# Register loads one step ahead and single accumulations in a graph-attention kernel on one core

## The edit

VectorE's register loads move: the slots (`places`) and the count of gathers (`need`) of step n + 1 are loaded behind the product and the weighing of step n, and the block numbers of step n + 1 behind the last accumulation of step n. The four accumulations, which stood two before the product, one before the weighing and one before the reduction, stand one behind the sums, one behind the product, one behind the weighing and one behind the reduction; a step that starts a batch holds its rescaling in the place of the first. TensorE's loads for its edge terms and queries move likewise: those for step n + 2 stand behind the queries of step n + 1 and behind the aggregation.

```diff
--- before.py
+++ after.py
@@ -885,8 +885,9 @@
 
             def draining_step(n):
 
-                blocks = blocks_of(EngineType.DVE, dve, n - LAG - 1)
+                blocks = seen["blocks"]
                 weigh(n)
+                load_blocks(n + 1)
                 if starts_batch(n):
                     rescale(n, blocks)
                 for i in range(GI):
@@ -894,13 +895,26 @@
                     if i < 3:
                         softmax(n, i)
 
+            seen = {"blocks": None, "places": None, "need": None}
+
+            def load_places(n):
+                if live(n):
+                    seen["places"] = numbers(EngineType.DVE, dve, n, 2 * GI, 3 * GI, 0, TR - 1)
+
+            def load_need(n):
+                if live(n):
+                    dve.wait_ge(rec_in[n // GB % BR], 16 * (n // GB // BR + 1))
+                    seen["need"] = V.value_load(rec[0:1, n // GB % BR, n % GB, GI:GI + 1], min_val=KNOWN + 1, max_val=NTG + KNOWN + GI)
+
+            def load_blocks(n):
+                if live(n - LAG - 1):
+                    seen["blocks"] = blocks_of(EngineType.DVE, dve, n - LAG - 1)
+
             def step(n):
                 j = n // GB
                 here = live(n)
-                blocks = blocks_of(EngineType.DVE, dve, n - LAG - 1) if live(n - LAG - 1) else None
+                blocks, places, need = seen["blocks"], seen["places"], seen["need"]
                 if here:
-                    places = numbers(EngineType.DVE, dve, n, 2 * GI, 3 * GI, 0, TR - 1)
-                    need = V.value_load(rec[0:1, j % BR, n % GB, GI:GI + 1], min_val=KNOWN + 1, max_val=NTG + KNOWN + GI)
                     dve.wait_ge(e_ps, n + 1)
                     wait(dve, alpha_done, n - 1)
                     wait(dve, wv_last, n - VR + 1)
@@ -918,19 +932,20 @@
                 add_item(n, 0 - late, blocks)
                 if late:
                     rescale(n, blocks)
-                add_item(n, 1 - 2 * late, blocks)
                 softmax(n, 0)
                 if here:
                     dve.wait_ge(q_ps, n + 1)
                     dve.wait_ge(v_done, n + 1)
                     V.tensor_tensor(keys[:, n % 2, :, :, 0:C], keys[:, n % 2, :, :, 0:C],
                                     p_qd[:].rearrange("e (i h c) -> e i h c", i=GI, h=H), ALU.mult).then_inc(prod_done, 1)
-                add_item(n, 2 - 2 * late, blocks)
+                load_places(n + 1)
+                add_item(n, 1 - late, blocks)
                 weigh(n)
+                load_need(n + 1)
+                add_item(n, 2 - late, blocks)
+                softmax(n, 1)
                 if late:
-                    add_item(n, 1, blocks)
-                softmax(n, 1)
-                add_item(n, 3 - late, blocks)
+                    add_item(n, 2, blocks)
                 if here:
                     dve.wait_ge(prod_done, n + 1)
                     if n % GB == 0:
@@ -939,11 +954,13 @@
                     t0 = GI * (n % GB)
                     V.tensor_reduce(alpha[:, j % 2, :, t0:t0 + GI].rearrange("e h i -> e i h"),
                                     keys[:, n % 2, :, :, 0:C], axis=AX.X, op=ALU.add).then_inc(alpha_done, 1)
-                if late:
-                    add_item(n, 3, blocks)
+                add_item(n, 3, blocks)
+                load_blocks(n + 1)
                 softmax(n, 2)
 
             dve.wait_ge(setup, 9)
+            load_places(0)
+            load_need(0)
             part = -(-NB // (LAG - 1))
             for n in range(NG + LAG + 1):
 
@@ -1061,7 +1078,7 @@
 
                 if not live(n):
                     return
-                tiles = numbers(EngineType.PE, pe, n, GI + 1, 2 * GI, 0, GI - 1)
+                tiles = seen["tiles"]
                 pe.wait_ge(at_sb, n + 1)
                 wait(pe, v_done, n)
                 T.matmul(p_e[:, 0:D], at[:], we4[:, 0, :], start=True, stop=True)
@@ -1070,11 +1087,21 @@
                                     start=True, stop=True)
                 last.then_inc(e_ps, 1)
 
+            seen = {"tiles": None, "blocks": None}
+
+            def load_tiles(n):
+                if live(n):
+                    seen["tiles"] = numbers(EngineType.PE, pe, n, GI + 1, 2 * GI, 0, GI - 1)
+
+            def load_blocks(n):
+                if live(n):
+                    seen["blocks"] = blocks_of(EngineType.PE, pe, n)
+
             def queries(n):
 
                 if not live(n):
                     return
-                blocks = blocks_of(EngineType.PE, pe, n)
+                blocks = seen["blocks"]
                 pe.wait_ge(st_sb, n + 1)
                 wait(pe, prod_done, n)
                 for i in range(GI):
@@ -1153,14 +1180,20 @@
                 else:
                     softmax(n, 1)
                     queries(n + 1)
+                    load_tiles(n + 2)
                     sums(n)
+                    load_blocks(n + 2)
                 softmax(n, 2)
 
             pe.wait_ge(setup, 8)
             pe.wait_ge(we_in, 16 * GI)
+            load_tiles(0)
+            load_blocks(0)
             transposes(0)
             edge_terms(0)
             queries(0)
+            load_tiles(1)
+            load_blocks(1)
             for n in range(NG + LAG + 1):
                 step(n)
 
```

## The computation

```python
h = relu(layernorm(x))
q, k, v = h @ Wq + bq, h @ Wk + bk, h @ Wv + bv        # per node, 4 heads x 32
e  = edge_attr @ We                                    # per edge
kj, vj = k[src] + e, v[src] + e
alpha = einsum('ehc,ehc->eh', q[dst], kj) / sqrt(32)
ex    = exp(alpha - segment_max(alpha, dst)[dst])
alpha = ex / (segment_sum(ex, dst)[dst] + 1e-16)
agg   = segment_sum(vj * alpha[:, :, None], dst)
out   = agg + h @ Wskip + bskip
y     = x + out + gelu(gelu(out @ W1 + b1) @ W2 + b2)
```

## Baseline

| | before |
|---|---|
| time, median of 3 | 2431.54 us (2431.27 to 2431.63) |
| profiled execution: its time | 2429.75 us |
| profiled execution: span | 2428.0 us |
| VectorE busy | 1984.1 us (82%) |
| TensorE busy, matmuls | 1911.3 us (79%) |
| ScalarE busy | 1649.2 us (68%) |
| GpSimd busy | 1573.8 us (65%) |
| granted TensorE clock, mean | 0.979 |

### One profiled run, no edit

One profiled execution on the slowest core, in us unless ns is written; L12 is line 12 of the kernel. 1 busy time (PEld: TensorE's weight loads), 2 busy tenths in 40 slices (PEclk: granted clock), 3 DMA queues, 4 the chain that ended last, 5 costly groups with the idle time before them and its releaser, 6 DMA issues. The chain is left out here.

```text
span 2428.0 us, 64204 instructions
## 1 busy us (share of the span) xinstructions
PE 1911.3 (79%) x14040; PEld 1574.0 (65%) x14040; DVE 1984.1 (82%) x5692; ACT 1649.2 (68%) x5236; POOL 1573.8 (65%) x1652
## 2 busy tenths in 40 slices
PE   6867777877887777777777777877777777887779
PEld 2346666666776666666666666666666666666644
DVE  7858888888888888888888888888888888888866
ACT  4546776777777767676777777777677777776636
POOL 4237777766767666676666776767767766677314
PEclk9989999999999999999999999999999999999979
DMA  8856444444444444444444444444444444444228
GB/s 214 242 171 182 121 118 122 118 113 112 117 110 116 108 113 113 105 117 113 109 112 111 115 115 110 116 110 115 112 111 115 112 115 112 111 112 114 62 76 244
DMA packets 406228, 299.31 MB, mean 123 GB/s; under 512 B 266444, under 2 KB 354374, under 8 KB 405744
## 3 DMA queue, kind: packets, MB, share of 16 engines
q0 software_dynamic: 76912, 211.15, 30.6%
q1 hardware_dynamic: 328960, 84.17, 15.6%
HBM read 265.21 MB, written 33.65 MB: 123 GB/s over the span
## 5 line engine op out<-in xcount | busy, mean ns | idle before, releaser
L785 POOL DMA_INDIRECT tkv<-kv_rows,sidx x1564 | 1491.8, 954 | 630.2 <-issue 485.3
L911 DVE TENSOR_TENSOR sums<-tkv,p_e 128x256 f32<-128x256 f32 x1664 | 588.6, 416 | 302.4 <-DMA tkv<-kv_rows,sidx 165.8
L1081 PE MATMUL p_qd<-qt,st 128*128 x3328 | 490.7, 292 | 78.2 <-DVE sums L926 77.0
L970 ACT ACTIVATE onehot<-iota_f,ndl 128x128 f32<-128x128 f32 x1664 | 526.4, 389 | 9.3 <-DMA ndl<-item_nodes 9.2
L811 DVE TENSOR_TENSOR acc<-acc,p_ag 128x132 f32 x1640 | 463.1, 282 | 65.3 <-DVE acc L811 13.6
L1081 PEld LDWEIGHTS p_qd<-qt,st 128*128 128x128 f32 x3328 | 414.8, 195 | 151.3 <-issue 146.8
L1067 PE MATMUL p_e<-we,at 128*128 128x128 f32 x832 | 193.6, 315 | 358.5 <-DVE sums L911 358.2
L1104 PE MATMUL p_ag<-wv,onehot 128*128 128x132 f32 x3280 | 458.6, 281 | 21.0 <-DVE acc L811 14.9
L1104 PEld LDWEIGHTS p_ag<-wv,onehot 128*128 128x128 f32 x3280 | 411.8, 193 | 33.2 <-DVE acc L811 25.2
L1067 PEld LDWEIGHTS p_e<-we,at 128*128 128x128 f32 x832 | 125.0, 189 | 444.9 <-issue 256.6
L998 ACT ACTIVATE wv<-sums,ex 128x33 f32<-128x33 f32 x1664 | 394.6, 313 | 11.0 <-issue 11.0
(11 more groups left out here) (168 smaller groups left out, 1294.6 us busy)
## 6 DMA issues: line engine op xcount, KB each, us to landing
tkv<-kv_rows,sidx POOLq DMA_INDIRECT x1564
araw<-in_edge_attr_dram SPq DMA_DIRECT2D x384, 64.0 KB
kv_rows<-nodes SPq DMA_DIRECT2D x13, 896.0 KB, 4.4
skip<-skip_rows SPq DMA_DIRECT2D x24, 256.0 KB, 3.3
x<-in_x_dram SPq DMA_DIRECT2D x24, 256.0 KB, 3.6
out_dram<-res SPq DMA_DIRECT2D x24, 256.0 KB, 2.6
skip_rows<-nodes SPq DMA_DIRECT2D x13, 448.0 KB, 5.5
xs<-in_x_dram SPq DMA_DIRECT2D x29, 128.0 KB, 3.3
```

The source lines that it names most:

```text
L785: nc.gpsimd.indirect_dma_start(out=tkv[:, t % TR, :], out_offset=None, in_=kv_dram, in_offset=bass.IndirectOffsetOnAxis(ap=sidx[:, j % SR, ...
L911: last = V.tensor_tensor(sums[:, k:v + 1:v - k, i, :, 0:C], tkv[:, bass.ds(places[i], 1), :].rearrange("e a (t h c) -> e (a t) h c", t=2, ...
L970: last = S.activation(onehot[:, slot, i, :], iota_f[:], ACT.Square, bias=ndl[:, j % 2, t:t + 1])
L1081: last = T.matmul(p_qd[:, i * P:(i + 1) * P], st[:, i, :], qt[:, bass.ds(blocks[i], 1), :].rearrange("p a d -> p (a d)"), start=True, stop ...
```

## Measured

Faster: a run takes 5.6% less time than it did.

| | before | after |
|---|---|---|
| time, median | 2431.40 us (2430.41 to 2431.63) | 2294.12 us (2291.43 to 2295.51) |
| ratio, 95% interval | 1 | 0.9435 (0.9418 to 0.9451) |
| span of the profiled execution | 2428.0 us | 2289.6 us |
| VectorE busy | 1984.1 us | 1975.7 us |
| GpSimd busy | 1573.8 us | 1613.5 us |

The account below looks back on a forecast made before the run. VectorE's savings, about 0.65 us a step or 265 us over 408 full steps, were taken as capped by GpSimd's 145 us of waiting (2,431.5 - 145 = 2,287 us). Four fifths, 115 us, gave 2,316 us, range 2,283 to 2,372.

Parts of the forecast that it names:

- That GpSimd would become the pace: Long middle stage: with VectorE the quicker, GpSimd's gathers set the time, with only 145 us of other waiting to lose.
- That the loads would hide beside long operations: VectorE's step: place and count loads run beside product and weighing; 0.3 us of idle time stay, some 0.4 us go.
- the rival to this: Mid-step loads don't overlap product and weighing, holding up weighing and TensorE's aggregation: about 2,450 us; chance of slower 0.03.
- The estimate of 0.4 us a step: Idle time before VectorE's first edge sum of a step: some 0.4 us go by moving its register loads.
- That splitting the accumulations would give 0.26 us a step: VectorE's step: a pair takes 0.72 us as the second accumulation waits for the first; splitting it gives 0.26 us.
- That TensorE's loads add nothing: TensorE's register loads lie in its slack, so moving them adds nothing of its own.
- The cap: GpSimd's gathers: at most 145 us of waiting, chiefly for free slots, can go, giving 2,287 us; four fifths, 115 us, taken.

## Looking back

### Why the prediction was right, and where a term of it was not

The forecast was 2,316 us with a range from 2,283 to 2,372; 2,294 us were measured. The main cause of the gain is the move of VectorE's register loads. With that move alone the kernel took 2273.0 us against 2430.9, 158 us less, and more than the whole change gave.

*That GpSimd would become the pace.* Right. Of the gathers' idle time 145 us before was not their own issue gap, and 2.4 us after. A run in which only the gathers became shorter, because the weighing read a constant from PSUM in place of the softmax weights from SBUF, shows it directly: 49 us less of gather time, VectorE's busy time unchanged, 48 us less of kernel time.

*That the loads would hide beside long operations.* Right: the load of the slots hides entirely behind the product, and the rival to this, loads in mid-step that hold up the step, shows only as 0.15 us of idle time behind the weighing. The estimate of 0.4 us a step, 163 us over 408 steps, is near the 158 us that the move alone gave, but that is in part luck: that run too was at GpSimd's pace (gathers 1505.9 us busy, with 6.7 us of other waits than their gap), and VectorE still waited 85.0 us for gathers in it, so that what the move takes from VectorE is more than the kernel's gain shows.

*That splitting the accumulations would give 0.26 us a step.* This term is wrong in size and in sign. The split alone made the kernel slower, 2451.2 against 2430.9 us; on top of VectorE's loads it cost 24.5 us (2297.5 against 2273.0). The 81 us that the pairs cost did go from VectorE (51 us of idle time ahead of the accumulations, 30 us of busy time), but with the loads at the head of the step, idle time there grew by 110 us. As far as the traces show, that is because an accumulation of 0.28 us had taken the place of the reduction of 0.68 us as the operation beside which the loads ran. The price was read from the pair by itself, without asking what stood ahead of the loads once the pair was taken apart. With the loads moved, that side no longer counts, since the step waits for gathers there; what the split costs then is longer gathers, 27.0 us.

*That TensorE's loads add nothing.* Right: with them put back the kernel took 2297.5 us against 2294.1, and the intervals of the two ratios overlap.

*The cap.* The 145 us in which the gathers waited for more than their own gap were taken as the most that could come, and four fifths of it as the likely part. Two things were missed. The gathers' own time isn't fixed: it grew by 40 us (1491.8 to 1532.0), because VectorE, now in step with the gathers, starts its weighing 0.02 to 0.36 us ahead of a gather 214 times, against 41 times before, and such a gather mostly takes 1.15 us and not 0.95. And the stretch behind the last gather shrank by 26 us, since fewer filled slots are left to work off. From first to last gather the gain is 112 us (the 142.5 us of waits that went and 9 us of shorter gaps, less the 40 us), behind it 26 us. So two terms that the forecast put at nothing, 40 us lost and 26 us won, largely cancel, and part of the closeness of the forecast is luck.

What stays open: why single accumulations bring the weighings to this place beside the gathers, 214 times against 89 with the pairs, and why one more operation on VectorE in each step brings them still closer (164 gathers within 0.05 us of a weighing's start, and gathers 20.8 us longer in all). That they lie there is counted from the timelines; what puts them there was not tested.

### What to carry to other kernels

Register loads at the head of a step cost what sticks out beside the last operation before them, so ask which operation stands there before moving a short one to the end. Once two engines run at one pace, their operations meet at a fixed place step after step; a collision of 0.2 us that was rare (41 of 416 steps) then comes in every other step (214). Where an engine paces with idle gaps of its own, small work put on it may fall into the gaps: a test by doubling a cost must put it where it can't hide.

### What the runs showed of the hardware

A gather that starts while VectorE weighs two SBUF tensors takes longer: in the changed kernel 211 of the 214 gathers that start 0.02 to 0.36 us behind the weighing's start take 1.05 us or more, mostly 1.15 in place of 0.95; with one of the two inputs in PSUM, 0 of 187 in the same place. The long gathers end 1.38 us behind the start of the weighing of 0.56 us, so that one which starts 0.05 us behind it takes 1.34 us. VectorE's other operations in the kernel before agree. Counted are gathers that start 0.02 us or more behind an operation's start and more than 0.18 us ahead of its end: beside a scan of two 128x128 SBUF tensors (L853, L860) 33 of 33 take 1.00 us or more; beside the same kind of scan with one input in PSUM (L839, L849) 0 of 38; and beside the edge sums, the product, the reduction and the accumulations, which read at most one SBUF tensor, 0 of 809. A weighing that starts later, within the gather, doesn't lengthen it (gathers with the weighing 0.1 to 0.15 us or more behind their start average 0.95 us). The Trainium skill, page "SBUF — State Buffer", section "Who interferes with whom", says that a VectorE instruction with two SBUF inputs contends with a GpSimd instruction that reads SBUF. The trace agrees for these gathers, with 0.2 us for most; they take their indices from an SBUF tile, though no run here shows which access of a gather is held up.

GpSimd's gap of 0.30 us between two gathers can hold a memset of 0.12 us: with it the gap beside it shrinks to 0.19 us, and gathers still start every 1.25 us.
